# A third bank for key scores, and turned maxima moved into the query-score banks

### What does this kernel compute?

```python
q = split_heads(query @ Wq.T + bq)            # (2, 16, 256, 8)
k = split_heads(key @ Wk.T + bk)              # (2, 16, 512, 8)
v = split_heads(value @ Wv.T + bv)
scores = einsum('bhtd,bhsd->bhts', q, k) / sqrt(8)
scores = where(mask[:, None, None, :], scores, -inf)
attn = softmax(scores, axis=-1)
out = einsum('bhts,bhsd->bhtd', attn, v)      # heads joined, then
return out @ Wo.T + bo
```

### Which lines change?

Key scores go round three banks (4, 5, 7) and wait for the exponential three groups back instead of two. The turned maxima go to bank 0 from the second step on, and the turned sums to bank 2; both are banks of query scores, so the turn waits until the maximum of the group in that bank is taken, and the next group in that bank waits for the insertion or the division. The third and fourth query projections, which stood behind the first and the second query-score group, stand behind the second and the fourth.

```diff
+        KBANK = (4, 5, 7)
...
-        O4 = tiles(psum[:, 7, :]).rearrange("p t (h w) -> p t h w", h=4)
+        O4 = tiles(psum[:, 2, :]).rearrange("p t (h w) -> p t h w", h=4)
...
             if m >= 2:
                 pe.wait_ge(s_xm, m - 1)
+            if m % 4 == 2 and m >= 6:
+                pe.wait_ge(s_xq, (m - 2) // 4)
+            if m % 8 == 3 and m >= 19:
+                pe.wait_ge(s_xo, (m - 11) // 8)
...
                     if a == 0:
-                        pe.wait_ge(s_xe, n - n % 4 + j - 1)
+                        if n - n % 4 + j >= 3:
+                            pe.wait_ge(s_xe, n - n % 4 + j - 2)
...
-                    ins = pe.matmul(psum[:, 4 + j % 2, a * S:a * S + S], KX[r, t, k:k + 128], Qx[r, t, b * S:b * S + S],
+                    ins = pe.matmul(psum[:, KBANK[(n - n % 4 + j) % 3], a * S:a * S + S], KX[r, t, k:k + 128], Qx[r, t, b * S:b * S + S],
...
-            pe.wait_ge(s_xm, 4 * s + 4)
-            if s:
-                pe.wait_ge(s_xq, s)
-            if s >= 4:
-                pe.wait_ge(s_xo, (s - 2) // 2)
+            pe.wait_ge(s_xm, min(4 * s + 5, 4 * STEPS) if s else 4)
             for i in range(2):
-                ins = pe.transpose(psum[:, 7, i * 128:i * 128 + 128], mxt[:, s % 2, i, :], ident)
+                ins = pe.transpose(psum[:, 0 if s else 7, i * 128:i * 128 + 128], mxt[:, s % 2, i, :], ident)
...
             pe.wait_ge(s_xc, t + 1)
-            pe.wait_ge(s_xq, min(2 * t + 4, STEPS))
+            pe.wait_ge(s_xm, min(8 * t + 18, 4 * STEPS))
...
             for m in range(2):
                 q4_scores(pe, m)
-                q4_project(pe, m + 2)
-            for m in range(2, 5):
+            q4_project(pe, 2)
+            for m in range(2, 4):
                 q4_scores(pe, m)
+            q4_project(pe, 3)
+            q4_scores(pe, 4)
             q4_turn(pe, 0)
```

More of the change, by code:

```diff
@@ L1348, in k4_scores @@
                 k = b * SC + (2 * pair + a) * 128
-                ins = pe.matmul(psum[:, 4 + n % 2, a * S:a * S + S], KX[r, t, k:k + 128], Qx[r, t, b * S:b * S + S],
+                ins = pe.matmul(psum[:, KBANK[n % 3], a * S:a * S + S], KX[r, t, k:k + 128], Qx[r, t, b * S:b * S + S],
                                 start=True, stop=True)
@@ L1379, in v4_turn @@
             for i in range(TT):
-                ins = pe.transpose(psum[:, 7, i * 128:i * 128 + 128], OS[:, i * 128:i * 128 + 128], ident)
+                ins = pe.transpose(psum[:, 2, i * 128:i * 128 + 128], OS[:, i * 128:i * 128 + 128], ident)
             ins.then_inc(s_xr, 1)
@@ L1442, in stage4_scalar @@
                     act.wait_ge(s_xp, (n - PS4) // 4 + 1)
-                act.activation(P4[:, n % PS4, :], psum[:, 4 + n % 2, :], ACT.Exp, scale=SCALE4).then_inc(s_xe, 1)
+                act.activation(P4[:, n % PS4, :], psum[:, KBANK[n % 3], :], ACT.Exp, scale=SCALE4).then_inc(s_xe, 1)
                 if n % 16 == 3 and n > 16:
@@ L1474, in put_max @@
                 t, q = s // 2, slice(s % 2 * S, s % 2 * S + S)
-                dve.scalar_tensor_tensor(Qx[:, t, q], psum[:, 7, 0:S], at["sel"][:, SEL_MAX:SEL_MAX + 1],
+                dve.scalar_tensor_tensor(Qx[:, t, q], psum[:, 0 if s else 7, 0:S], at["sel"][:, SEL_MAX:SEL_MAX + 1],
                                          Yq[:, t, q].bitcast(F32), ALU.mult, ALU.add).then_inc(s_xq, 1)
```

### Where does the old version spend its time?

One profiled execution on the slowest core, in us unless ns is written; L12 is line 12 of the kernel. 1 busy time (PEld: TensorE's weight loads), 2 busy tenths in 40 slices (PEclk: granted clock), 3 DMA queues, 4 the chain that ended last, 5 costly groups with the idle time before them and its releaser, 6 DMA issues.

```text
span 405.8 us, 6013 instructions
## 1 busy us (share of the span) xinstructions
PE 351.0 (86%) x1997; PEld 248.8 (61%) x1997; DVE 233.2 (57%) x473; ACT 193.5 (48%) x418; POOL 127.6 (31%) x148
## 2 busy tenths in 40 slices
PE   5698969699999994999999977698989876999992
PEld 4356747477888872677777754343433435898892
DVE  2749448899887885357666754865766114212123
ACT  2157425567777762345655504355555522553430
POOL 2060055378444458303665421000000005234400
PEclk9999977899999999699999995557879575999997
DMA  7600003023343350000000003000000001032210
GB/s 238 251 2 1 0 7 98 0 67 107 110 113 120 103 181 2 0 0 2 1 2 2 1 2 104 0 2 1 2 2 0 2 0 27 2 104 60 96 27 26
DMA packets 10085, 18.89 MB, mean 47 GB/s; under 512 B 1096, under 2 KB 3024, under 8 KB 9936
## 3 DMA queue, kind: packets, MB, share of 16 engines
q1 hardware_dynamic: 10064, 18.61, 14.7%
HBM read 18.35 MB, written 0.26 MB: 46 GB/s over the span
## 4 chain that ended last, share of the span: by engine, by line
PE 64%; DVE 14%; issue 10%; ACT 6%; DMA 2%; POOL 2%; POOLq 0%; SPq 0%; DVEq 0%; ACTq 0%
PE psum L233 7%; PE psum L235 6%; PE psum L234 6%; PE psum L1320 6%; PE psum L1367 5%; PE psum L1602 3%; PE psum L1143 3%; PE psum L1099 2%; PE psum L1130 2%; ACT exp L1443 2%; PE psum L210 2%; DVE h_weighted L865 2%; ACT h_hi L808 1%; DMA expert_up_raw<-up_w 1%; PE psum L918 1%
## 5 line engine op out<-in xcount | busy, mean ns | idle before, releaser
L205 POOL TENSOR_TENSOR rstd<-vare,minus_half 128x4 f32<-128x4 f32 x6 | 6.1, 1016 | 150.0 <-DVE vare L195 137.9
L1443 ACT ACTIVATE exp<-psum 128x512 f32<-128x512 f32 x64 | 34.7, 595 | 31.2 <-PE psum L1320 27.2
L780 POOL TENSOR_TENSOR pair_lo<-pair_raw,pair_hi 128x384 fp32r<-128x384 f32 x33 | 35.8, 1087 | 38.6 <-ACT pair_hi L813 38.4
L1467 DVE TENSOR_REDUCE max<-psum 128x2 f32<-128x1024 f32 x32 | 38.6, 1223 | 8.1 <-PE psum L1304 7.5
L233 PE MATMUL psum<-xh,pair_hi 128*128 128x512 f32 x98 | 41.9, 427 | 0.4 <-POOL pair_lo L1572 0.4
L235 PE MATMUL psum<-xl,pair_hi 128*128 128x512 f32 x98 | 40.8, 416 | 0.0
L234 PE MATMUL psum<-xh,pair_lo 128*128 128x512 f32 x98 | 40.7, 416 | 0.0
L1320 PE MATMUL psum<-q_packed_with_max,k_packed 32*128 32x256 f32 x124 | 29.2, 441 | 7.4 <-ACT exp L1443 6.0
L1320 PEld LDWEIGHTS psum<-q_packed_with_max,k_packed 32*128 32x128 f32 x124 | 17.7, 246 | 28.3 <-ACT exp L1443 22.1
L1655 DVE SCALAR_TENSOR_TENSOR experts_summed<-psum,comb,experts_summed 128x128 f32<-128x128 f32 x32 | 9.0, 345 | 43.0 <-PE psum L1602 43.0
L1636 ACT ACTIVATE expert_hidden<-psum,expert_up_bias 128x512 f32<-128x512 f32 x32 | 21.9, 687 | 20.0 <-PE psum L235 19.7
(11 more groups left out here) (297 smaller groups left out, 784.6 us busy)
## 6 DMA issues: line engine op xcount, KB each, us to landing
pair_raw<-pairs_w SPq DMA_DIRECT2D x33, 256.0 KB, 2.6
expert_up_raw<-up_w SPq DMA_DIRECT2D x8, 258.0 KB, 2.9
expert_down_raw<-down_w SPq DMA_DIRECT2D x8, 256.0 KB, 2.6
head_w_raw<-heads_w SPq DMA_DIRECT2D x8, 192.0 KB, 4.2
pk_cross<-pack_cross SPq DMA_DIRECT2D x1, 1026.5 KB, 8.9
pk_masked<-pack_masked SPq DMA_DIRECT2D x1, 646.5 KB, 10.1
pk_heads<-pack_heads SPq DMA_DIRECT2D x1, 577.0 KB, 9.5
pk_front<-pack_front SPq DMA_DIRECT2D x1, 448.0 KB, 3.5
```

The lines of the kernel that those rows point to most:

```text
L780: pool.tensor_tensor(wlo[:, slot, :], raw[:, slot, 0:384], whi[:, slot, 0:384].bitcast(F32), ALU.subtract).then_inc(s_wlo, 1)
L1443: act.activation(P4[:, n % PS4, :], psum[:, 4 + n % 2, :], ACT.Exp, scale=SCALE4).then_inc(s_xe, 1)
L1467: dve.tensor_reduce(rows[:, 2 * pair:2 * pair + 2, ROW_MAX], psum[:, 2 * (m % 2):2 * (m % 2) + 2, :], AX, ALU.max).then_inc(s_xm, 1)
```

### How long did it take before?

| what | value |
|---|---|
| time, median of 3 (lowest to highest) | 407.76 us (406.22 to 408.18) |
| profiled execution: its time, its span | 407.89 us, 405.8 us |
| busy share of the span: PE, DVE, ACT | 86%, 57%, 48% |
| one exponential (L1443, 64 of them) | 595 ns |
| one maximum (L1467, 32 of them) | 1,223 ns |
| granted TensorE clock, 250 to 278 us | 0.50 |
| the same, 278 to 286, 294 to 302, 310 to 318 us | 0.93, 0.81, 0.88 |
| the same, 318 to 326 us | 0.50 |
| PE busy, 270 to 278, 278 to 286, 318 to 326 us | 8.00, 6.41, 8.00 us |
| one insertion of maxima (L1475) | 484 ns |

### What was predicted before the run?

At full clock VectorE was taken as the bound left, about 7 us a step. Five steps gave 5 us and the start 1.7 us, about 6.5 us in sum, so 401.3 us, 8 in 10 between 396.5 and 406.5.

### Did it help?

Run time went down by 3.1%.

| | before | after |
|---|---|---|
| time, median (lowest to highest) | 407.97 us (406.22 to 409.08) | 394.14 us (392.93 to 395.62) |
| ratio, with its 95% interval | | 0.9686 (0.9646 to 0.9726) |
| span of the profiled execution | 405.8 us | 391.8 us |

The kernel is 13.8 us faster; 401.3 us was forecast, with 396.5 to 406.5 as the range.

The account below looks back on a forecast made before the run.

Parts of the forecast that it names:

- the loop of waits: Fifth attention: scores of group n wait for the exponential of group n-2; three banks give about 0.6 us slack per pass.
- the start: First four maxima, back to back, take about 5.3 us instead of 7: 1.7 us less, all on the path.
- the stall that was counted: Among the first four maxima, a short stall for a projection: about 5.3 us where back to back they need 4.9.
- way to a slower kernel: Every turn holds TensorE for the extra maximum, 1.23 us in seven steps, less 1.7 us: 414.7 us; slower 0.05.
- VectorE as the bound that is left: At full clock four maxima, one insertion and a fixed gap take 6.4 us a step, about 7 with splits and normalisations.
- 1.0 us for each of five steps: Gain in the five steps of eight groups after the third turn, 8.37 us each before: 5 us together.
- the two steps ahead of those: At half clock, 250 to 278 us, TensorE is full, so the step before the clock rises gains little.
- the tail's clock: Tail, 0.50 from 318 to 326 us: would gain if fuller TensorE keeps the clock high; or it stays low longer.

### Why was the prediction right in direction and half in size?

**Main cause.** The kernel became 13.8 us faster (407.97 to 394.14 us) because key scores no longer wait for the exponential two groups back. With that one wait put back, and everything else of the change kept, the kernel took 410.4 us, no less than before.

**What the slack does, at equal clock.** At a granted clock of 1.00 a pass of two key-score groups took 1.71 us in the kernel before (293.84 to 295.55 us) and 1.22 to 1.32 us with three banks, and the last step (from the seventh turn to the eighth) fell from 8.19 us at 0.93 to 6.63 us at 0.94. At 0.50 the first step (from the first turn of maxima to the second) fell from 9.10 to 8.05 us, and was back at 9.02 us with the one wait put back. So the loop of waits is the cause, and not only a faster TensorE. Part of the 13.8 us did come through a higher clock; the last paragraph of this section says what is known of that.

**Right: the loop and, nearly, the start.** The forecast named the loop from exponential to key scores and put its slack at 0.6 us per pass; 0.4 to 0.5 us was measured. It put 1.7 us on the first four maxima running back to back, and the first turn came 1.5 us sooner. Two misses cancel in that: the maxima ran 4.67 us without the stall that was counted, and ended 2.3 us sooner, but the turn then came 0.8 us after the last of them, behind the moved projection and a group of query scores (254.64 to 256.94 us on the chain). The forecast's way to a slower kernel, 414.7 us, was that every turn holds TensorE for the extra maximum, 1.23 us in seven steps. Measured were 2.3 us over four turns, and 1.2 us of query scores waiting for divisions. These waits do count in one step, from 278.34 us on, which took 8.37 us at 0.80 and had taken 8.13 us at 0.79.

**Half wrong: VectorE as the bound that is left.** The forecast stopped the gain at a step of 6.4 us, about 7 with splits and normalisations, because VectorE's four maxima, insertion and gap came to that. Measured were 6.94 us a step on average over five steps. That agreement is in part luck: it is the mean of one step of 8.37 us at a clock of 0.80 and four of 6.42 to 6.84 us at 0.94 to 1.00. In steps with a split or a division VectorE is on the chain, and maxima over half the keys (0.69 instead of 1.22 us each) shortened such steps, from 6.93 to 6.25 us at a clock near 0.75 and from 6.84 to 6.43 us at 1.00. In the steps without, the same shorter maxima left 6.42 and 6.44 us at 6.38 and 6.36. There the chain in the kernel after runs from one TensorE group to the next (L1369 is the attend, L1326 the key scores; start, duration):

```profile
273.46 0.64 PE psum L1369 x8
274.10 0.54 PE psum L1326 x2
...
274.75 0.57 PE psum L1369 x8
275.32 0.54 PE psum L1326 x2
```

Attend and scores alternate with nothing between but 0.1 us of other scores: within a pass at full clock, TensorE's own order is the pace. Two bounds lie close together, and the forecast saw one of them.

**Wrong: the sum.** Three terms were too small. The forecast took 1.0 us for each of five steps where its own figures gave 8.37 less 7, or 1.37; the rows gave 1.43, that is 7.2 us for 5, and some of this is the clock's, which was 0.68 to 0.93 in these steps before and 0.80 to 1.00 after. It gave nothing to the two steps ahead of those, holding TensorE to be full at half clock; they gave 2.5 us. In the first of them TensorE was not full: it was busy for 6.65 of 9.10 us, since the attends had not begun, and the slack saved 1.05 us at a clock of 0.50 in both kernels. In the second it was full before, 8.39 of 8.39 us, and the 1.46 us came with the clock, which rose one step sooner: a group of query scores first took 0.50 instead of 0.79 us at 268.3 us, and at 278.8 us before. And the forecast named the tail's clock as a doubt and left it out of the sum: the tail fell from 12.50 us at a clock of 0.50 to 9.95 us at 0.70. That last term is nearly all the clock's and not the bank's, since three banks with the shorter maxima took 12.24 us at 0.50 for this stretch, which has no maxima.

**What share is the clock's.** The two can't be added up apart. The slack saves 0.4 to 0.5 us a pass where TensorE has room, at either clock (in the first step, at 0.50, exponentials started 2.10 us apart before and 1.62 us after), and almost nothing where it is full, as in the tail at half clock (12.43 of 12.50 us). The mean clock from 250 us to the end of the attention rose from 0.67 to 0.79, and was 0.52 in one longer execution with the old wait. That the clock rose with the slack is in the rows; why it rose was not shown, and extra matmuls that filled TensorE's waits in the kernel before did not hold it (420.02 us). The two levels behind the means are those of the Trainium skill, "TensorE: Matmul & The Clock Gate", Part 1 (1.2 and 2.4 GHz). The trace agrees, with stretches at 0.50 and at 1.00 and a pair of key-score matmuls at 0.58 and 0.39 us.

### What carries over to other kernels?

When a consumer's wait and a producer's wait close a loop, count the banks in it: with two, the scores of a pass waited for exponentials of the pass just before it, and a third bank took a pass from 1.71 to 1.22 us. Find the third bank by sharing banks whose readers have already gone by, and look for the waits that this adds: here they stood on the chain of the one step that gained nothing. Price each stretch by whether the producer has room at the clock it runs at: the same edit gave 1.05 us in a step at half clock in which TensorE was busy for 6.65 of 9.10 us, and about 0.3 us in the whole tail, where it was full.

### What did the runs show that was not expected?

A busy TensorE is not enough to see the clock high. With filler matmuls in the kernel before, TensorE was busy for 15.56 of 15.56 us from 284.44 us on, at a mean granted clock of 0.52; its clock had been 1.00 from 275.98 us until then, and it had waited 1.20 us for an exponential at 283.17 us. In the kernel before itself, TensorE was busy for 10.00 of 10.00 us from 268 to 278 us at 0.50. What raises and drops the clock is not settled by these runs.

Maxima over 256 instead of 512 keys took 0.69 instead of 1.22 us each, 32 times, which is 17 us less work for VectorE; the kernel before gained 2.2 us from it and the kernel after 1.9 us by the medians. In the kernel after, the stretches to the first and the second turn fell from 10.99 to 9.80 and from 8.05 to 6.59 us, the latter with a clock of 0.73 instead of 0.50. The last five steps did not gain in sum (35.29 us against 34.70): the first three took 6.36 to 6.43 us at 1.00, but the last two ran at 0.60 and 0.72 and took 8.45 and 7.67 us.
